# A graph-convolution block on one core: the norms' lag cut from three groups to two

## The diff under test

The lag of the norms goes from three groups to two. VectorE makes both unit vectors before the Newton step, runs the Newton step in one piece, and then takes the statistics, between two shifts of one column each instead of one of two columns. ScalarE takes the root after the first split, and each relu waits for its own shift. TensorE sums the squares of both slices before it does the two Gram steps, and begins with 18 products of zeros (before, 3, 3, 3, 3, 4 and 8 of them stood in the first three steps; now 5, 7, 2 and 10 stand in the first two). The slices whose split VectorE does are j = 0 of groups 8, 12, ... 28 (six), not j = 1 of groups 2, 6, ... 26 (seven).

```diff
-    LEAD = 3
+    LEAD = 2
 def on_vector(g, j):
-    return j == 1 and g % 4 == 2 and g < NG - 4
+    return j == 0 and g % 4 == 0 and g > 4
 # GpSimd, ScalarE, TensorE: i - 4 becomes i - LEAD - 1, and i - 5 becomes i - LEAD - 2
 # ScalarE, relu(j)
-                    if j == 0:
-                        act.wait_ge(ln_ready, q)
+                    act.wait_ge(ln_ready, (q - 1) * G + j + 1)
 # ScalarE, first_half
-                if new:
-                    relu(0)
-                if i < NG + LEAD and not second:
-                    take_root()
-                if new:
-                    square(0)
-                    relu(1)
-                if second:
-                    take_root()
-                if old:
-                    hi_part(0)
-                if new:
-                    square(1)
+                if new:
+                    relu(0)
+                    square(0)
+                if old:
+                    hi_part(0)
+                if i == LEAD + 1:
+                    relu(1)
+                if i < NG + LEAD:
+                    act.wait_ge(power_ready, q + 1)
+                    nc.scalar.activation(root[:, i % 2], power[:, q], ACT.Sqrt).then_inc(root_ready, 1)
+                if new:
+                    if i != LEAD + 1:
+                        relu(1)
+                    square(1)
                 if old:
                     hi_part(1)
 # VectorE, first_half
+                if i > LEAD + 1:
+                    unit_vectors(i, 0)
                 if LEAD <= i < NG + LEAD:
                     dve.wait_ge(summed, (q - LEAD + 1) * G)
                     ...
-                if units_first:
-                    unit_vectors(0)
-                    unit_vectors(1)
-                if not first and i + 1 < NG:
-                    bn_stats(q + 1, i + 1, 0)
-                if i >= 5 and on_vector(i - 5, 1):
-                    split_unit_vectors()
+                if i >= LEAD + 1:
+                    unit_vectors(i, 1)
                 if live:
                     dve.wait_ge(root_ready, q + 1)
-                    newton[0]()
-                if not first and i + 1 < NG:
-                    bn_stats(q + 1, i + 1, 1).then_inc(stats_ready, 1)
-                if live:
-                    newton[1]()
-                if i > LEAD + 1:
-                    unit_vectors(0)
-                if live:
-                    newton[2]()
-                if i > LEAD + 1:
-                    unit_vectors(1)
-                if live:
-                    newton[3]().then_inc(inv_ready, 1)
-                ...
+                    for part in newton[:3]:
+                        part()
+                    newton[3]().then_inc(inv_ready, 1)
+                    dve.wait_ge(inv_ready, q + 1)
+                if i < NG:
+                    make_shift(0)
+                if i >= LEAD + 1 and on_vector(i - LEAD - 1, 0):
+                    split_unit_vectors()
+                if i <= LEAD:
+                    make_shift(1)
+                if i + 1 < NG:
+                    bn_stats(q + 1, i + 1, 0)
+                if i == LEAD:
+                    unit_vectors(i + 1, 0)
+                if i + 1 < NG:
+                    bn_stats(q + 1, i + 1, 1).then_inc(stats_ready, 1)
                     dve.wait_ge(stats_ready, q + 2)
+                if LEAD < i < NG:
+                    make_shift(1)
 # TensorE, first_half
                 for j in range(G):
                     if 0 <= i - 2 < NG:
                         sum_squares(j)
-                    if i < 5:
-                        add_zeros(8 if i == 4 and j == 1 else 4 if i == 4 else 3)
-                    if 0 <= i - 5 < NG:
-                        gram_step((q - 5) * G + j, i - 5, j, p, i - 5 == NG - 1 and j == G - 1)
+                    if i < 4:
+                        add_zeros(((5, 7), (2, 10))[i - 2][j])
+                    if i == 4:
+                        gram_step(j, 0, j, 0, False)
+                for j in range(G):
+                    if 1 <= i - LEAD - 2 < NG:
+                        gram_step((q - LEAD - 2) * G + j, i - LEAD - 2, j, p, i - LEAD - 2 == NG - 1 and j == G - 1)
+            add_zeros(18)
```

More of the change, by code:

```diff
@@ L327, in first_half @@
                                                 ALU.subtract).then_inc(square_split[j], 1)
-                    if 0 <= i - 4 < NG and not on_vector(i - 4, j):
-                        b, k = (q - 4) * G + j, ((i - 4) * G + j) % 4
+                    if 0 <= i - LEAD - 1 < NG and not on_vector(i - LEAD - 1, j):
+                        b, k = (q - LEAD - 1) * G + j, ((i - LEAD - 1) * G + j) % 4
                         pool.wait_ge(hi_ready, b + 1)
@@ L332, in first_half @@
                                                 ALU.subtract).then_inc(lo_ready, 1)
-            for q in range(1, 5):
+            for q in range(1, 9):
                 first_half(q, q)
[L336 to L339, removed]
+            with pool.Fori(9, 30, 4) as q:
+                for i in range(9, 13):
+                    first_half(q + (i - 9), i)
+            for q in range(33, NG + LEAD + 1):
                 first_half(q, q)
@@ L389, in hi_part @@
                 def hi_part(j):
-                    b = (q - 4) * G + j
+                    b = (q - LEAD - 1) * G + j
                     act.wait_ge(wide_ready, b + 1)
-                    of = bank[j][:] if on_vector(i - 4, j) else wide[:, ((i - 4) * G + j) % 4]
+                    of = bank[j][:] if on_vector(i - LEAD - 1, j) else wide[:, ((i - LEAD - 1) * G + j) % 4]
                     nc.scalar.activation(parts[:, b, 0, :], of, ACT.Copy).then_inc(hi_ready, 1)
-                new, old = 0 <= i - 1 < NG, 0 <= i - 4 < NG
-                def take_root():
+                new, old = 0 <= i - 1 < NG, 0 <= i - LEAD - 1 < NG
+                if new:
[6 more added lines that the diff above has]
+                if i < NG + LEAD:
                     act.wait_ge(power_ready, q + 1)
                     nc.scalar.activation(root[:, i % 2], power[:, q], ACT.Sqrt).then_inc(root_ready, 1)
-                second = i == 1
                 if new:
-                    relu(0)
-                if i < NG + LEAD and not second:
-                    take_root()
-                if new:
-                    square(0)
-                    relu(1)
-                if second:
-                    take_root()
-                if old:
-                    hi_part(0)
-                if new:
+                    if i != LEAD + 1:
+                        relu(1)
                     square(1)
@@ L415, in first_half @@
                     hi_part(1)
-            for q in range(5):
+            for q in range(9):
                 first_half(q, q)
-            with act.Fori(5, 30, 4) as q:
-                for i in range(5, 9):
-                    first_half(q + (i - 5), i)
+            with act.Fori(9, 30, 4) as q:
+                for i in range(9, 13):
+                    first_half(q + (i - 9), i)
             for q in range(33, NG + LEAD):
@@ L533, in first_half, with unit_vectors @@
                                       (newton_a, newton_b, newton_c), q + 1)
-                def unit_vectors(j):
-                    b, u = (q - 4) * G + j, (i - 4) % NS
+                def unit_vectors(i, j):
+                    b, u = (q - LEAD - 1) * G + j, (i - LEAD - 1) % NS
+                    if i == LEAD + 1:
+                        b = j
                     dve.wait_ge(bcast_ready, b + 1)
                     to = wide[:, (u * G + j) % 4]
-                    if on_vector(i - 4, j):
+                    if on_vector(i - LEAD - 1, j):
                         to = bank[j][:]
-                    elif i - 4 >= 2:
-                        dve.wait_ge(lo_ready, split_count(i - 6, j) + (not on_vector(i - 6, j)))
+                    elif i - LEAD - 1 >= 2:
+                        g = i - LEAD - 3
+                        dve.wait_ge(lo_ready, split_count(g, j) + (not on_vector(g, j)))
                     nc.vector.scalar_tensor_tensor(out=to, in0=h_ring[:, u, j], scalar=XN_SCALE,
@@ L546, in split_unit_vectors @@
                 def split_unit_vectors():
-                    b = (q - 5) * G + 1
+                    b = (q - LEAD - 1) * G
                     dve.wait_ge(hi_ready, b + 1)
-                    nc.vector.tensor_tensor(parts[:, b, 1, :], bank[1][:], parts[:, b, 0, :],
+                    nc.vector.tensor_tensor(parts[:, b, 1, :], bank[0][:], parts[:, b, 0, :],
                                             ALU.subtract).then_inc(vector_lo_ready, 1)
@@ L564, in first_half @@
                     add_eps.then_inc(power_ready, 1)
-                first, units_first = i == 0, i == LEAD + 1
-                if units_first:
-                    unit_vectors(0)
-                    unit_vectors(1)
-                if not first and i + 1 < NG:
-                    bn_stats(q + 1, i + 1, 0)
-                if i >= 5 and on_vector(i - 5, 1):
```

(53 more changed lines are left out.)

## The program it belongs to

```python
h = relu(layernorm(x, axis=-1))                  # x: (64, 128, 512) = (b, l, n)
xn = transpose(h, (2, 0, 1))                     # (n, b, l)
x_norm = xn / maximum(norm(xn, axis=-1), 1e-12)  # unit vectors along l
sim = einsum('nbl,mbl->nm', x_norm, x_norm) / B  # 512 x 512
mask = the k = 153 largest of each row, without the diagonal
A = where(mask, sim, 0);  d = rsqrt(A.sum(axis=0));  An = d[:, None] * A * d[None, :]
out = x + einsum('sd,sbl->dbl', An, einsum('nbl,lo->nbo', xn, adj)) + bias
```

## Baseline

| | before |
|---|---|
| median of 3 runs | 368.6 us (367.39 to 369.05) |
| the profiled execution's own time | 368.9 us |
| its span | 367.1 us |
| TensorE busy | 354.5 us (97%) |
| VectorE busy | 246.7 us (67%) |
| ScalarE busy | 238.8 us (65%) |
| GpSimd busy | 207.5 us (57%) |
| TensorE's share of the chain that ended last | 90% |

### One profiled run, no edit

How to read it: one execution, slowest core, us unless ns; L and a number is a source line. 1 busy time by engine, 2 the same in 40 slices (tenths; PEclk the granted TensorE clock), 3 DMA queues, 4 the chain that set the end, 5 groups by cost and what they waited for, 6 DMA issues and landing times.

```text
span 367.1 us, 11089 instructions
## 1 busy us (share of the span) xinstructions
PE 354.5 (97%) x3290; PEld 235.0 (64%) x3290; DVE 246.7 (67%) x706; ACT 238.8 (65%) x402; POOL 207.5 (57%) x198
## 2 busy tenths in 40 slices
PE   2899999999999999999999999999999999999997
PEld 0477888888888888899996444444444444444444
DVE  6798888888888857799866554545454555555442
ACT  4889999899999983598889444454434443454440
POOL 1688999999999996210304553544444444535330
DMA  7533343344333123000000367556765666656633
GB/s 236 168 121 116 131 152 118 114 119 151 130 114 115 57 81 150 2 4 3 2 4 2 127 217 225 183 193 200 226 185 208 181 229 206 197 186 211 225 118 114
DMA packets 26594, 50.64 MB, mean 138 GB/s; under 512 B 1744, under 2 KB 2128, under 8 KB 26576
## 3 DMA queue, kind: packets, MB, share of 16 engines
q1 hardware_dynamic: 26576, 50.40, 41.8%
HBM read 33.62 MB, written 16.78 MB: 137 GB/s over the span
## 4 chain that ended last, share of the span: by engine, by line
PE 90%; DVE 5%; ACT 3%; issue 1%; DMA 1%; DVEq 0%; ACTq 0%
PE gram L1070 11%; PE gram L1072 11%; PE gram L1071 11%; PE gram L967 9%; PE bank L926 7%; PE gram L972 5%; PE gram L974 5%; PE own_bank L1072 4%; PE own_bank L1070 4%; PE own_bank L1071 4%; PE cross L969 4%; PE bank L1002 2%; PE bank L1001 2%; PE bank L1000 2%; PE small L945 2%; PE gram L1000 1%
## 5 line engine op out<-in xcount | busy, mean ns | idle before, releaser
L351 POOL TENSOR_TENSOR parts<-wide,parts 128x512 f32 x64 | 74.1, 1160 | 100.7 <-ACT parts L435 100.7
L435 ACT ACTIVATE parts<-wide 128x512 f32 (+1 forms) x64 | 40.5, 633 | 84.4 <-DVE wide L868 84.4
L879 DVE SCALAR_TENSOR_TENSOR h_ring<-gram,out_scale,x_ring 128x512 f32<-128x512 f32 x48 | 36.0, 751 | 63.5 <-PE gram L1072 61.1
L967 PE MATMUL gram<-parts 128*128 (+4 forms) x256 | 76.1, 298 | 0.0
L1070 PE MATMUL gram<-an_hi,parts 128*128 128x512 f16 x192 | 72.8, 379 | 0.5 <-ACT parts L431 0.5
L1071 PE MATMUL gram<-an_hi,parts 128*128 128x512 f16 x192 | 72.8, 379 | 0.0
L1072 PE MATMUL gram<-an_lo,parts 128*128 128x512 f16 x192 | 72.8, 379 | 0.0
L326 POOL TENSOR_TENSOR squares_lo<-squares 128x512 f16<-128x512 f32 x64 | 66.5, 1044 | 10.3 <-ACT squares L386 10.3
L331 POOL TENSOR_TENSOR parts<-wide,parts 128x512 f32 (+1 forms) x57 | 66.2, 1163 | 9.4 <-ACT parts L393 9.4
L969 PE MATMUL cross<-parts 128*128 (+1 forms) x256 | 56.0, 219 | 0.0
L378 ACT ACTIVATE h_ring<-x_ring,shift,inv 128x512 f32<-128x512 f32 x64 | 51.2, 800 | 3.1 <-DVE shift L593 3.1
(11 more groups left out here) (162 smaller groups left out, 710.9 us busy)
## 6 DMA issues: line engine op xcount, KB each, us to landing
x_ring<-in_x_dram SPq DMA_DIRECT2D x63, 512.0 KB, 4.0
out_dram<-h_ring SPq DMA_DIRECT2D x31, 512.0 KB, 3.0
x_ring<-in_x_dram SPq DMA_DIRECT2D x2, 256.0 KB, 3.0
out_dram<-h_ring SPq DMA_DIRECT2D x1, 256.0 KB, 2.0
out_dram<-h_ring SPq DMA_DIRECT2D x2, 128.0 KB, 1.7
w<-in_adj_dram SPq DMA_DIRECT2D x1, 64.0 KB, 4.1
bias_t<-in_L_gnn_bias_dram SPq DMA_DIRECT2D x1, 0.5 KB, 4.3
```

Of the source, the lines that this page charges most:

```text
L351: nc.gpsimd.tensor_tensor(parts[:, b, 1, :], wide[:, k], parts[:, b, 0, :], ALU.subtract).then_inc(xw_lo, 1)
L967: nc.tensor.matmul(gram_row[i], hi_i, parts[:, b, 0, i * P:N], start=False, stop=final and i == NC - 1, skip_group_check=True)
```

## Timing with the edit

Change in run time: +2.8%.

The changed kernel takes 379.0 us against 368.7 us before (medians of six runs each): 1.0279 times as long, 95% interval 1.0259 to 1.0299. The forecast was 366.0 us. Three of the changed kernel's six runs took 378.1 to 378.3 us and three 379.6 to 379.8 at a slightly lower granted clock (0.995); the profiled one is among the first. Its span is 376.4 us against 367.1, so the trace holds 9.3 us of the difference.

What follows compares the result with a forecast made beforehand. TensorE was taken to bound the first half at 4.12 us a group; 3.3 us gained at the start less 0.7 us of new waits gave 2.6 us, hence 366.0 us, between 363.3 and 369.2.

Steps and rivals of the forecast that it cites:

- the first Gram product at about 18.4 us: Kernel start: shorter lag moves the first broadcast forward, so Gram work starts 3.7 us earlier, 3.3 us after remaining sums.
- the strongest way to a slower kernel: First half: VectorE's chain with the root's wait sets 4.3 us, 30 groups lose 5.4 us, 370.7 us; slower side 0.18.
- tight in the first eight groups: Early first half: GpSimd, busy 38.18 of 40 us, was said to get no relief in the first eight groups.
- the term for what is given back: First half: new waits were allowed to take 0.7 us from the 3.3 us gained at the start.
- a VectorE step of 4.0 to 4.1 us: First half: VectorE's need per group, from 3.6 us busy plus gap, shift and wait; called level with TensorE.
- TensorE still setting the pace: Once the pipeline is full: TensorE, never idle and with fixed work, was taken to bound each group's step at 4.12 us.
- one gap within the Newton step: VectorE's Newton step in one piece: lasts 0.83 us where its four operations are busy 0.73.
- a second shift: VectorE's step: the extra shift was put at about 0.16 us a group.
- a short wait: VectorE's step: a wait for the root, now behind ScalarE's first split; no separate size given.
- The 0.7 us for a split: VectorE's step: 0.7 us more in each of the six groups whose split VectorE takes.

## Looking back

### Why the prediction was wrong

The main cause of the 10.2 us: in its new order VectorE became the pacesetter of the first half, with no time to spare, so that the control of its loop and of ScalarE's, free before, was paid in full. Its step took 4.70 us in the mean over steps 10 to 29, where TensorE had set 4.12 before; that is 11.7 us over these 20 steps.

What held. The forecast put the first Gram product at about 18.4 us, 3.7 us earlier than before; it came at 18.06, 4.04 us earlier. It also named VectorE's chain, with the wait for the root, as the strongest way to a slower kernel. GpSimd, named as tight in the first eight groups, was busy 12.00 of 12 us from 28 to 40 us (11.06 before), but the two steps within that stretch took only 4.17 and 4.16 us (whether GpSimd or VectorE set them isn't shown); from 60 to 100 us, with steps of 4.5 us and more, it was busy 34.06 of 40 and didn't set the pace.

What failed. The step that failed is the term for what is given back: "I allow 0.7 us of new waits", resting on a VectorE step of 4.0 to 4.1 us, with 0.7 more in six of them, and so on TensorE still setting the pace. The stretch from the first to the last Gram product became 13.35 us longer (144.29 us against 130.94). Even the case named against the forecast, a pace of 4.3 us and 370.7 us in all, was too small. Its mechanism was right in that VectorE's chain, with a wait of 0.2 us a step for the root, set the pace; the size was not, for these reasons:

- VectorE's step was put together from busy time, one gap within the Newton step, a second shift and a short wait. Two of these sums were off, in opposite directions. The 3.6 us of busy time a group already held three splits (2.0 of the 40 us), and six splits were added again. The Newton step in one piece was taken as 0.10 us longer than its parts; by the traces it holds VectorE for 0.86 us up to the shift, where before its four operations held up what followed by 0.12, 0.06, 0.08 and 0.26 us, 0.52 in all. In the steps that are written out one by one the whole is 4.16 us, near the estimate.
- The loop's control had no term. In the loop, which runs steps 10 to 29, the same operations take about 4.5 us, and 4.7 to 4.76 in the step at its end. The excess lies where VectorE's aggregation, the addition behind it and the unit vectors follow one another, and at the wait for the root, not within the Newton step. With VectorE's loop written out and nothing else changed the kernel took 371.95 us instead of 379.0, and with ScalarE's as well 369.89. So the control of the two loops costs 9.1 us by these medians, 8.0 by the mean steps (4.70 and 4.30 us), most of the outcome.
- The kernel before has the same kind of loops, and there they cost next to nothing: with both written out it took 368.28 us, and 369.06 as it was, beside it (ratio 0.9976, 95% interval 0.9957 to 0.9995). TensorE set the pace there and VectorE had time to spare: without the loops it only waited longer for the root and for TensorE's sums. The gap was in sight, though: in the trace of before VectorE waits 1.8 us in 40 us between its own aggregation and the addition behind it, ten times. That stood on no path there, and the estimate left it out.
- The 0.7 us for a split was right (a step that has one takes 5.20 us beside 4.5), and as VectorE set the pace, five of the six lay on the path: without the splits on VectorE the kernel took 375.85 us, 3.1 us less.

With both loops written out and no split on VectorE the kernel takes 368.92 us, a ratio of 1.0014 to before: then GpSimd, busy 40.00 of 40 us, sets a step of 4.24 us. At that pace the steps from 10 to 30 take 2.5 us more than before, a large part of the 4.04 us that the start gains.

The rival, that the shorter lag itself costs the time by the round trip of the norms within a step, doesn't carry the outcome: with the shorter lag kept, both loops written out and no split on VectorE, nearly all of the 10.2 us is gone, and with the new orders and the old lag of three (and one operation of VectorE moved) the kernel took 387.27 us, not the 368 to 371 us which the rival would have given. What stays open is how VectorE's longer step divides among the Newton step in one piece, the statistics behind it, the two shifts and the wait for the root behind ScalarE's first split: none was undone alone, and the shorter lag with VectorE's old order wasn't tried.

The Trainium skill, Perfetto Trace Analysis, section "Identifying the Most-Contended Engine", finds the engine that binds by its occupancy, which for VectorE it also calls a fair measure of how close to its roofline it is; for TensorE it looks at the busy time of the weight loads and not of the matmuls. From 60 to 100 us this names the engine that the experiments name, but narrowly: VectorE was busy 34.61 of 40 us, GpSimd 34.06, ScalarE 33.36 and the weight loads 31.22. And at 87% VectorE's steps already set the pace; the measurement decides. The Trainium skill, Perfetto Trace Analysis, section "Per-engine timelines", has decoding, waiting and the spread of a semaphore outside the bar that the profile shows for VectorE; the trace agrees, since the aggregation and the addition behind it are 0.28 us apart from start to start written out and 0.63 at the loop's end, with bars of the same length.

### What to carry to other kernels

Measure an engine's need per step from start to start of one of its operations, not by busy time, and compare a step written out with one inside the loop before an order takes an engine's last spare time: here the two differed by 0.34 to 0.6 us, where the step written out, at 4.16 us, already had no room below TensorE's 4.12. Loop control that costs nothing while an engine has time to spare is paid in full when that engine sets the pace: under 1 us before, 8 to 9 us after. A shorter lag pays once, at the start (4 us here); whatever it adds to a step is paid in every group.

### What was unexpected of the hardware

The control of a loop, with nothing else changed, cost VectorE about 0.3 us a step of 14 operations (mean step 4.70 us, 4.40 written out), and ScalarE's about 0.1 us on the path of the root (4.40 to 4.30). Inside the loop, the step at its end took 0.2 us more than its neighbours (4.70 and 4.50).
